# Ternary MLP one sequence at a time with work spread over four engines, and Mamba gates by Tanh

## What was changed

Ternary layer: each step takes one sequence, and three sequences are under way, in four banks (one for transposes, two for the hidden layer, one for the output). Normalising and squares move to ScalarE, the sums over chunks to Pool, as two additions. The statistics are prepared in two parts, first four tiles and then 28, and the steps of quantising w1 and w2 alternate. Mamba: v * sigmoid(v) becomes (v/2) * (1 + tanh(v/2)); the halving sits in the scale and bias of the copy out of PSUM, and VectorE adds and multiplies in one instruction. ScalarE's stage 3 and the two late gate passes are gone; two small VectorE instructions ahead of the loop halve the biases. The diff, cut:

```diff
+    XT, HB, OB = g.pb[0], g.pb[1:3], g.pb[3]
+    o = OB[:, :].rearrange("p (a n) -> p a n", a=2)
+    tiles_of = (slice(0, 4), slice(4, NTILE))
+    last = NSEQ - 1
...
+    def dve_norm_outer(dve, part):
+        tiles = tiles_of[part]
+        mean = g.mv[:, :].rearrange("p (t k) -> p t k", k=2)[:, tiles, 0]
+        dve.wait_ge(rs2_ready, part + 1)
+        dve.tensor_tensor(g.rs12[:, tiles], g.rs2[:, tiles], g.rs[:, tiles], ALU.mult).then_inc(rs12_ready, 1)
+        dve.wait_ge(rs12_ready, part + 1)
+        dve.scalar_tensor_tensor(out=mrs12[:, tiles], in0=mean, scalar=-1.0, in1=g.rs12[:, tiles], op0=ALU.mult,
+                                 op1=ALU.mult).then_inc(scales_ready, 1)
+
+    def pool_norm(pool, part):
+        tiles = tiles_of[part]
+        pool.tensor_tensor(g.rs[:, tiles], t1[:, tiles], g.neg_half[:, tiles], ALU.pow).then_inc(rs_ready, 1)
+        pool.wait_ge(sum2_ready, 3 * part + 3)
+        pool.tensor_tensor(g.rs2[:, tiles], t2[:, tiles], g.neg_half[:, tiles], ALU.pow).then_inc(rs2_ready, 1)
...
+    def dve_quantise(dve, ws):
+        at = [0]
+
+        def both(f):
+            for j in U:
+                if at[0]:
+                    dve.wait_ge(wq_ready, at[0] + j - 1)
+                ins = f(j, ws[j], wr[j][:, :])
+                ins.then_inc(wq_ready, 1)
+            at[0] += 2
+        both(lambda j, w, v: dve.tensor_scalar(v, w, scale[:, j:j + 1], ROUND, ALU.mult, ALU.add))
+        both(lambda j, w, v: dve.tensor_scalar(v, v, -ROUND, 1.0, ALU.add, ALU.min))
+        both(lambda j, w, v: dve.tensor_scalar(v, v, -1.0, unit[:, j:j + 1], ALU.max, ALU.mult))
+        both(lambda j, w, v: dve.tensor_tensor(v, v, w, ALU.subtract))
+        both(lambda j, w, v: dve.tensor_tensor(w, w, v, ALU.add))
...
+    def pe_hidden(pe, s, u):
+        pe.wait_ge(xT_ready, s + 1)
+        if over(s, 1):
+            pe.wait_ge(a_ready, 2 * s)
+        for c in range(C4):
+            ins = pe.matmul(HB[c // 2][:, (c % 2) * 256:(c % 2 + 1) * 256], w1g[:, c * P:(c + 1) * P], xT[u][:, :],
+                            start=True, stop=True)
+            if c % 2:
+                ins.then_inc(h_psum, 1)
+
+    def pe_output(pe, s, u):
+        pe.wait_ge(a_ready, 2 * s + 2)
+        if over(s, 1):
+            pe.wait_ge(z_ready, s)
+        for h in range(2):
+            for c in range(C4):
+                ins = pe.matmul(OB[:, h * 256:h * 256 + W2], a[u][:, c, h * P:(h + 1) * P], w2g[:, c, :],
+                                start=(c == 0), stop=(c == C4 - 1))
+        ins.then_inc(w2_psum, 1)
...
+    def act_normalised(act, s, u):
+        if over(s, 2):
+            act.wait_ge(xT_psum, s - 1)
+        for h in range(2):
+            ins = act.activation(xn[u][:, h, :], g.x[:, ds(s * (2 * P) + h * P, P)], ACT.Identity,
+                                 bias=scale_of(mrs12, s * 2 + h), scale=scale_of(g.rs12, s * 2 + h))
+        ins.then_inc(xn_ready, 1)
+
+    def act_tokens(act, s, u):
+        act.wait_ge(xT_psum, s + 1)
+        if over(s, 2):
+            act.wait_ge(h_psum, 2 * s - 2)
+        act.activation(xT[u][:, :], XT[:, 0:256], ACT.Copy).then_inc(xT_ready, 1)
+
+    def act_hidden(act, s, u):
+        if over(s, 2):
+            act.wait_ge(w2_psum, s - 1)
+        for n in range(2):
+            act.wait_ge(h_psum, 2 * s + (n + 1))
+            for c in (2 * n, 2 * n + 1):
+                ins = act.activation(a[u][:, c, :], HB[n][:, (c % 2) * 256:(c % 2 + 1) * 256], ACT.Gelu,
+                                     bias=b1[:, c:c + 1])
+            ins.then_inc(a_ready, 1)
+
+    def act_squares(act, s, u):
+        act.wait_ge(a_ready, 2 * s + 2)
+        if over(s, 2):
+            act.wait_ge(a2_ready, s - 1)
+        act.activation(a2[u][:, :, :], a[u][:, :, :], ACT.Square).then_inc(sq_ready, 1)
+
+    def pool_sums(pool, s, u):
+        pool.wait_ge(sq_ready, s + 1)
+        pool.tensor_tensor(a2[u][:, 0:2, :], a2[u][:, 0:2, :], a2[u][:, 2:4, :], ALU.add).then_inc(half_ready, 1)
+        pool.wait_ge(half_ready, s + 1)
+        if over(s, 2):
+            pool.wait_ge(o_psum, s - 1)
+        pool.tensor_tensor(a2s[u][:, :], a2[u][:, 0, :], a2[u][:, 1, :], ALU.add).then_inc(a2_ready, 1)
+
+    def pool_power(pool, s, u):
+        if over(s, 2):
+            pool.wait_ge(z2_ready, s - 1)
+        pool.wait_ge(ve_ready, s + 1)
+        pool.tensor_tensor(r[u][:, :], m2[u][:, :], g.neg_half[:, 0:2], ALU.pow).then_inc(r_ready, 1)
...
+    def pe_step(pe, s, u, on=True, far=True):
+        w = 1 - u
+        if on:
+            pe_hidden(pe, s + 1, w)
+        if far:
+            pe_tokens(pe, s + 2, u)
+        pe_output(pe, s, u)
+        pe_squares(pe, s, u)
+
+    def act_step(act, s, u, on=True, far=True, farther=True):
+        w = 1 - u
+        if on:
+            act_hidden(act, s + 1, w)
+        if far:
+            act_tokens(act, s + 2, u)
+        if on:
+            act_squares(act, s + 1, w)
+        if farther:
+            act_normalised(act, s + 3, w)
+
+    def dve_step(dve, s, u):
+        dve_moments(dve, s, u)
+        dve_centred(dve, s, u)
+        dve_scaled(dve, s, u)
+        dve_result(dve, s, u)
+        dve_stats(dve, s, u)
+        dve_keep(dve, s, u)
+
+    def pool_step(pool, s, u):
+        pool_sums(pool, s + 1, 1 - u)
+        pool_power(pool, s, u)
...
-            def summed(i, more=True):
-                if more:
-                    tokens(i + 1)
-                for u in U:
-                    dve.wait_ge(a_ready[u], i + 1)
-                    dve.tensor_tensor(a2[u][:, :, :], a[u][:, :, :], a[u][:, :, :], ALU.mult).then_inc(sq_ready[u], 1)
-                for u in U:
-                    dve.wait_ge(sq_ready[u], i + 1)
-                    dve.tensor_reduce(a2s[u][:, :], a2[u][:, :, :].rearrange("p c t -> p t c"), AXX, ALU.add)\
-                        .then_inc(a2_ready[u], 1)
...
+            act.wait_ge(scales_ready, 1)
+            act_normalised(act, 0, 0)
+            act_tokens(act, 0, 0)
+            act_normalised(act, 1, 1)
+            act.wait_ge(fold_ready, 1)
+            act_hidden(act, 0, 0)
+            act_tokens(act, 1, 1)
+            act_squares(act, 0, 0)
+            act.wait_ge(scales_ready, 2)
+            act_normalised(act, 2, 0)
...
-            dve.tensor_tensor(uc[k][:, :, :], cv[:, :, :], e1[:, :, :], ALU.mult).then_inc(uc_ready, 1)
+            dve.scalar_tensor_tensor(out=uc[k][:, :, :], in0=e1[:, :, :], scalar=1.0, in1=cv[:, :, :],
+                                     op0=ALU.add, op1=ALU.mult).then_inc(uc_ready, 1)
...
-    def act_gate_log(act, s):
-        act.wait_ge(er_ready, s + 1)
-        act.activation(e2[:, :, :], e2[:, :, :], ACT.Ln, bias=1.0).then_inc(lr_ready, 1)
-
-    def act_gate_exp(act, s):
-        act.wait_ge(lr_ready, s + 1)
-        act.activation(e2[:, :, :], e2[:, :, :], ACT.Exp, scale=-1.0).then_inc(e2_ready, 1)
...
-                ins = act.activation(cv[:, c, :], UB[:, c * 256:(c + 1) * 256], ACT.Identity, bias=conv_all[:, c:c + 1])
+                ins = act.activation(cv[:, c, :], UB[:, c * 256:(c + 1) * 256], ACT.Identity, bias=half_b[:, c:c + 1],
+                                     scale=0.5)
             ins.then_inc(ub_ready, 1)
         if stage == 2:
             act.wait_ge(ub_ready, s + 1)
-            act.activation(e1[:, :, :], cv[:, :, :], ACT.Exp, scale=-1.0).then_inc(e_ready, 1)
-        if stage == 3:
-            act.wait_ge(e_ready, s + 1)
-            act.activation(e1[:, :, :], e1[:, :, :], ACT.Ln, bias=1.0).then_inc(e1_ready, 1)
-            if not first(s):
-                act_gate_log(act, s - 1)
-            act.wait_ge(e1_ready, s + 1)
-            act.activation(e1[:, :, :], e1[:, :, :], ACT.Exp, scale=-1.0).then_inc(rc_ready, 1)
-            if not first(s):
-                act_gate_exp(act, s - 1)
+            act.activation(e1[:, :, :], cv[:, :, :], ACT.Tanh).then_inc(rc_ready, 1)
         if stage == 9:
             act.wait_ge(r_psum, s + 1)
             if not first(s):
                 act.wait_ge(gr_ready, s)
             for c in range(ND):
                 ins = act.activation(rs[:, c, :], RB[:, c * 256:(c + 1) * 256], ACT.Identity,
-                                     bias=bin_[:, 2 + c:3 + c])
+                                     bias=half_b[:, 2 + c:3 + c], scale=0.5)
             ins.then_inc(r_ready, 1)
             act.wait_ge(r_ready, s + 1)
-            act.activation(e2[:, :, :], rs[:, :, :], ACT.Exp, scale=-1.0).then_inc(er_ready, 1)
+            act.activation(e2[:, :, :], rs[:, :, :], ACT.Tanh).then_inc(er_ready, 1)
...
-    ACT_WHEN = {1: (0,), 3: (1, 2), 4: (3,), 7: (4,), 8: (5,), 9: (6,), 11: (8, 9)}
+    ACT_WHEN = {1: (0,), 3: (1, 2), 7: (4,), 8: (5,), 9: (6,), 11: (8, 9)}
```

More of the change, by code:

```diff
@@ L2357, in ternary_mlp @@
     unit = sb("unit", [P, 2])
-    wr = sb("wr", [P, HID])
+    wr = [sb(f"wr{j}", [P, HID]) for j in U]
     w1g = sb("w1g", [P, HID])
@@ L2374, in ternary_mlp @@
[L2374 to L2377, removed]
```

(192 more changed lines are left out.)

101 lines of the change are left out of this document (13 added, 88 removed).

## What the kernel has to compute

```python
# x: tokens x 128. Each layer gets the plain layer norm of x and is added to x
def ternary_quant(w):
    scale = 1.0 / jnp.clip(jnp.mean(jnp.abs(w)), 1e-05)
    wq = jnp.clip(jnp.round(w * scale), -1.0, 1.0) / scale
    return w + jax.lax.stop_gradient(wq - w)
# ternary MLP, w1 (512, 128), w2 (128, 512); mean and variance are taken over the last axis
h = layer_norm(_layernorm(x), ln1_g, ln1_b)
h = gelu(h @ ternary_quant(w1).T + b1)
h = layer_norm(h, ln2_g, ln2_b)
x = x + h @ ternary_quant(w2).T + b2
# Mamba: silu(v) = v * sigmoid(v); 256 inner channels, 16 states, 4 taps
x0 = _layernorm(x)
u, res = jnp.split(layer_norm(x0, ln_gamma, ln_beta) @ W_in + b_in, 2, axis=-1)
u = silu(causal_conv(u, conv_w) + conv_b)
dt, B, C = jnp.split(u @ W_x, [64, 80], axis=-1)
delta = softplus(dt @ W_dt + b_dt)
# per token: h = exp(delta * A) * h + delta * u * B;  y = sum over states of h * C, and + u * D
y = selective_scan(u, delta, -exp(A_log), B, C, D) * silu(res)
x = x + y @ W_out + b_out + x0
```

## Where the time went without the edit

| What | Value |
| --- | --- |
| Median time | 3078.66 us |
| Profiled execution, its own time | 3071.34 us |
| Its span | 3069.2 us |
| Granted TensorE clock, mean of the span | 0.852 |
| Ternary layer, first and last VectorE instruction | 1836.71, 1984.55 us |
| First Gelu of the ternary layer | 1871.07 us |
| Ternary step, from the squares of one pair to the next | 1887.48 to 1901.88 us |
| Mamba, first product of the convolution gate, and the last of 16 | 2009.0, 2589.5 us |
| Share of busy time: TensorE, VectorE, ScalarE, Pool | 73%, 62%, 42%, 38% |
| Pool addition of 128x512, f32, elsewhere in the kernel | 1161 ns |
| Pool product of 128x256, f32 (four in 2.77 us) | 0.69 us |
| ScalarE normalising of two 128x128 tiles in Mamba | 0.87 us |

### One profiled run, no edit

How to read it: one execution, slowest core, us unless ns; L and a number is a source line. 1 busy time by engine, 2 the same in 40 slices (tenths; PEclk the granted TensorE clock), 3 DMA queues, 4 the chain that set the end, 5 groups by cost and what they waited for, 6 DMA issues and landing times. The chain is left out here.

```text
span 3069.2 us, 47277 instructions
## 1 busy us (share of the span) xinstructions
PE 2227.3 (73%) x15098; PEld 1531.8 (50%) x15098; DVE 1896.1 (62%) x5160; ACT 1299.1 (42%) x2754; POOL 1156.5 (38%) x1207
## 2 busy tenths in 40 slices
PE   2899999999986872293788975668888888640380
PEld 0566666666675661172355545545555555430270
DVE  3677777777767663014567647858888888553016
ACT  2354544545432450031245542267777777200130
POOL 2342424333311014452211111167777777404451
PEclk9899999999996685596689887779999999755695
DMA  7300000000020000122323230000000000000122
GB/s 212 106 1 0 0 0 0 0 0 0 0 62 0 0 0 24 53 71 73 83 62 82 72 93 0 0 0 1 0 0 0 0 0 0 0 0 30 53 65 73
DMA packets 105856, 93.76 MB, mean 31 GB/s; under 512 B 12268, under 2 KB 92294, under 8 KB 105606
## 3 DMA queue, kind: packets, MB, share of 16 engines
q1 hardware_dynamic: 98086, 76.85, 9.0%
q0 software_dynamic: 7680, 15.81, 1.6%
HBM read 62.15 MB, written 46.26 MB: 35 GB/s over the span
## 5 line engine op out<-in xcount | busy, mean ns | idle before, releaser
L2860 POOL TENSOR_SCALAR mb_w<-mb_duT,mb_bT 128x256 f32<-128x256 f32 x512 | 465.2, 928 | 144.3 <-PE bank L2870 133.4
L38 POOL TENSOR_TENSOR scrap<-ones 128x1 f32<-128x1 f32 x96 | 20.0, 208 | 806.3 <-DVE gla_ss L420 486.9
L2796 DVE TENSOR_TENSOR_SCAN mb_hs<-mb_dA,bank 128x512 f32<-128x512 f32 x256 | 300.6, 1203 | 31.5 <-issue 24.8
L2889 PE MATMUL bank<-mb_hc,ident 128*128 128x512 f32 x512 | 252.3, 616 | 24.6 <-DVE mb_hc L2806 23.4
L2140 DVE TENSOR_REDUCE ra_mx<-bank 128x2 f32<-128x512 f32 x256 | 166.3, 686 | 95.9 <-PE bank L2017 94.3
L2851 ACT ACTIVATE mb_dA<-mb_delta,mb_A 128x255 f32<-128x255 f32 x512 | 217.7, 495 | 4.7 <-DVE mb_hs L2796 4.5
L2226 ACT ACTIVATE ra_pT<-bank 128x512 f32<-128x512 f32 x256 | 139.4, 596 | 128.5 <-PE bank L2037 127.5
L1791 ACT ACTIVATE e_hid<-bank,e_b 128x512 f32<-128x512 f32 (+1 forms) x128 | 81.2, 634 | 237.9 <-PE bank L1810 235.0
L2870 PE MATMUL bank<-ident,mb_w 128*128 128x128 f32 x1024 | 150.1, 280 | 35.7 <-DVE mb_hs L2796 26.3
L1802 PE MATMUL bank<-ident,e_x 128*128 128x128 f32 x112 | 18.8, 292 | 199.3 <-DMA e_x<-queue 199.3
L1774 POOL DMA_INDIRECT results<-e_y,e_x x112 | 107.5, 960 | 147.6 <-DVE e_y L1845 122.6
(11 more groups left out here) (523 smaller groups left out, 6229.4 us busy)
## 6 DMA issues: line engine op xcount, KB each, us to landing
results<-const_empty SPq DMA_DIRECT2D x2, 4096.0 KB
e_got<-results SPq DMA_DIRECT2D x32, 256.0 KB, 3.4
rope_rows<-ra_part SPq DMA_DIRECT2D x48, 128.0 KB, 1.9
ra_k<-rope_rows SPq DMA_DIRECT2D x32, 192.0 KB, 3.2
ra_q<-rope_rows SPq DMA_DIRECT2D x32, 192.0 KB, 4.0
queue<-const_spare_rows SPq DMA_DIRECT2D x1, 4128.0 KB
e_x<-queue SPq DMA_DIRECT2D x8, 516.0 KB
e_w<-in_L_ffn_w SPq DMA_DIRECT2D x2, 2048.0 KB, 8.1
```

The source lines that it names most:

```text
L2796: dve.tensor_tensor_scan(hs[n // 2 % 2][:, n % 2, :, :].rearrange("p c t -> p (c t)"), dA[n % RD][:, :, :].rearrange("p c t -> p (c t)"), ...
L2860: ins = pool.tensor_scalar(w[n % RH][:, h, :], duT[k][:, h, :], bT[k][:, h, n:n + 1], None, ALU.mult)
L2889: ins = pe.matmul(YB[:, :], g.ident[:, :], hc[grp % 2][:, j, :, :].rearrange("p c t -> p (c t)"), start=(n == 0), stop=(n == NS - 1))
```

## A guess before measuring

The prediction took VectorE to bound the ternary loop, and VectorE's wait for the next gate value to cost time in Mamba. 3078.7 - 42 (ternary) - 38 (Mamba) gave about 2998 us, 8 in 10 between 2974 and 3022.

## Measured

Run time went down by 2.3%.

The changed kernel takes 3008.59 us (median of four runs, 3006.72 to 3010.11) against 3078.97 us for the kernel before, measured beside it (3078.53 to 3080.64). The ratio is 0.9769, with a 95% interval of 0.9754 to 0.9785: 70.4 us less. The predicted time was 2998 us with a range of 2974 to 3022, so the measured one lies inside, 10.6 us above the middle.

What follows compares the result with a forecast made beforehand.

Steps and rivals of the forecast that it cites:

- That VectorE set the pace of the ternary loop, and that its lost work is gained time: Ternary loop: VectorE, busy 90.34 of 101 us, loses about 3.6 us a sequence; 5.1 us a sequence where 7.2 stood.
- The sum for the ternary layer, 42 us: Ternary layer: some 14 us ahead of the first Gelu, and 33 us in the loop less some 5, make 42 us.
- The lead-in: Start of the ternary layer to first Gelu (34.1 us): shorter Pool powers run beside the reductions; some 14 us go.
- The loop: Ternary loop: 16 x 2.1 is 33 us gained, of which a longer fill and drain give back some 5.
- filling and draining: Ternary loop: a longer fill and drain give back some 5 us of the 33 gained.
- Half a table load a sequence: Ternary loop, ScalarE: 0.6 us of its about 4.6 us a sequence goes to half a table load.
- Pool's sums cost nothing on VectorE: Ternary loop: the sum over chunks (3.75 us a pair) leaves VectorE; Pool has about 2.6 us a sequence; no interference priced.
- Tanh needs no table load beside Exp, so the wait of 41.1 us goes: Mamba gates: one Tanh pass replaces three ScalarE passes and two table loads; VectorE's 41.1 us in 15 waits vanish.
- 2.3 us a sequence remain in Mamba, 38 us in all: Mamba: part returns as waiting for TensorE; 2.3 us a sequence, 35 us, plus about 3.5 at the start, make 38.
- Mamba's start: Start of the Mamba layer: about 3.5 us gained, part of the layer's 38 us.
- The rival named for a slower kernel: Tanh shares no table with Exp, two loads a gate; late ternary hand-overs, 8 us a sequence: about 3092 us; slower 0.03.

## Looking back

### Why the prediction was right on the whole, and where its terms missed

The measured outcome is 70.4 us less, from 3079.0 to 3008.6 us, against 80 us predicted. The main cause is this: the ternary layer is 44.9 us shorter, 14.3 ahead of its first Gelu and 30.6 behind it, since VectorE lost squares, sums and normalising and at the same time each step takes one sequence with three under way. Mamba is 24.8 us shorter, since two gates need one ScalarE pass each and no table loads.

- **That VectorE set the pace of the ternary loop, and that its lost work is gained time.** Right for the change as a whole: a sequence took 7.2 us and takes 4.75; 5.1 was predicted. But neither half does it by itself. With the new stages and squares and sums back on VectorE the kernel took 3039.2 us, 30.6 above the kernel after, with VectorE busy 89% and 6.8 us a sequence, and with the granted clock at 1.00 as in the kernel after. With squares and sums moved and the old stages of two sequences it took 3094.4 us, 13 more than the kernel before: VectorE's normalising of the next pair stood ahead of TensorE's W2 products through TensorE's queue, the freed time became waiting, and beside Pool's additions that normalising took 2.45 us longer. With the normalising moved too, that kernel took 3070.2 us, 13 less than before.
- **The sum for the ternary layer, 42 us.** It measured 44.9. The lead-in was put at 14 and measured 14.3: two Pool powers of 5.43 us in a row became two of 1.01, the reductions over the weights start beside them, 12.0 us sooner in the layer, and the first tokens are transposed ahead of the fold, another 2.3 us. The loop was put at 33 less 5 for filling and draining, and measured 30.6. That the sum came so near is in part luck: the pace gained 39 us in place of 33, and filling and draining gave back some 8.6 in place of 5. Half a table load a sequence, which the sum had for ScalarE, did not come: the loop loads once, where before it loaded in each turn.
- **Pool's sums cost nothing on VectorE.** This step was passed over, and missed. VectorE's copy of 128x4 statistics takes 0.17 us alone and up to 1.25 us beside a Pool addition of 1.27 us; with squares and sums back on VectorE, so that Pool adds nothing, every copy took 0.17. With normalising on VectorE beside Pool's additions in the old stages, four tiles took 3.63 us in place of 1.18. The Trainium skill, page "SBUF — State Buffer", section "Who interferes with whom", states that VectorE in its two-port modes and GpSimd hold a shared pair of ports as an exclusive lock, and names copies and tensor-by-scalar instructions; a copy and a Pool addition that start 0.03 us apart and take 1.27 us each agree with it. In the new stages the additions mostly meet two small instructions, the copy and a product of 128x2, so it stays under 1 us a sequence. With only the normalising put back on VectorE there, the kernel took 3020.1 us, 7 to 12 more than after.
- **Tanh needs no table load beside Exp, so the wait of 41.1 us goes.** Right. Four loads of 1.28 us a sequence became two, around the Ln of delta, and VectorE no longer waits for the gate. The Trainium skill, page "ScalarE: Activation LUTs", section "Table sets: the hidden batching unit", lists Tanh in the set of Exp; the trace agrees, as no Tanh has a load. With the Tanh gates alone the kernel took 3055.5 us against 3081.0, 25.5 less.
- **2.3 us a sequence remain in Mamba, 38 us in all.** This is the term that was mis-sized: 24.8 us. The wait was 2.74 us a sequence, and 0.87 of it came back, as the prediction had it, at TensorE, whose output product and next inputs are not done earlier: 38.63 us became 36.77, a gain of 1.87 at the full clock. The prediction gave back 0.44, although it had read 0.7 from the trace, which would have left 2.04 us a sequence, 31 in all. With the output written to another tile, so that the gate's product no longer waits, the kernel took 3011.5 us and a sequence the same 36.77: the wait moved on to the scan. The rest came through TensorE's clock, which the prediction did not have in it: the granted clock falls from 2.4 to 1.2 GHz for 3.4 us in most sequences (four matmuls take 3.20 us in place of 1.88), and a sequence then takes 37.55 us. Eleven such sequences of 15 cost about 8.6 of the 13.2 us that are missing. Mamba's start gained 3.2 us of the 3.5 predicted.

The rival named for a slower kernel did not come: no Tanh brought a load, and with its hand-overs a sequence of the ternary loop takes 4.75 us, not 8. Its 3092 us were put too low for what it describes: 16 times 0.8 us for the hand-overs is all of it, and the loads that it names have no term.

What stays open is why the clock falls there. The traces show where: 15 us after the convolution gate's product (16 with the gated output in another tile), 1.2 to 1.5 us after the end of a wait of 1.74 us that TensorE has there for VectorE's scan. So it is in all traces between the second sequence and the last. The loop before has the same wait, and its clock fell at the same place, but once in 15 sequences. From 2203 to 2206 us of the trace of after, around one such fall, TensorE is busy 1.73 us; before, at the same place of a sequence (2215 to 2218 us), it was busy 1.69 us and the clock held, so the load there doesn't tell the two apart. Once the clock has fallen in the new Mamba loop, it falls in every sequence that follows, 37.55 us apart. It is not the new ternary layer, as it falls with the Tanh gates alone too, after nine sequences instead of four.

### What to carry to other kernels

Taking work off the busiest engine pays only if what it does next isn't wanted sooner by another engine's queue: follow the chain through every queue, and look for an instruction for the next step that stands ahead of one for this step. Before moving additions to Pool, look at what VectorE does at that moment, and price its copies, its tensor-by-scalar instructions and its products of two SBUF tiles as if they waited for Pool. A wait that is removed is worth the distance to the next engine's readiness, not its own length: the removed 2.74 us were worth 1.87, and removing the next one, 0.87, was worth nothing.

### What the runs showed of the hardware that was not expected

- A VectorE copy of 128x4 beside a Pool addition of 128x512 takes 1.27 us, as long as the addition; alone it takes 0.17.
- Both Mamba loops can lose TensorE's full clock for 3.4 us at the same place of a sequence, behind a wait of 1.74 us. The loop before, of 38.63 us a sequence, lost it once; the loop after, of 36.77 us, lost it in every sequence once it had lost it (0.95 on average). In the ternary layer the new loop is the better one: 0.88 before, 1.00 after.
- The ternary loop before had seven loads of ScalarE's table, 1.28 us each; with squares on ScalarE in the same stages, and the first turn written out ahead of the loop, there was one. Which of the two did it is not shown.
